# Attention block on one core: inverses of the softmax sums stored compactly and spread by loads, projection groups interleaved, and a new TensorE order

### Which function is being tuned?

```python
# x [2, 2048, 1024]; 32 query heads, 8 key/value heads (G = 4), head size 32
xn  = layernorm(x)                        # no weights, eps 1e-5
q, k, v = xn @ Wq.T, xn @ Wk.T, xn @ Wv.T # q, k rotated (RoPE)
s   = softmax(causal(q @ k.T / sqrt(32))) @ v @ Wo.T   # grouped heads, float32
g   = silu(xn @ (qw * sw).T + bias)       # qw: int32 weights of 8 bits
out = x + s * g
```

### Which lines change?

Three parts. In phase A the 22 groups come in a mixed order instead of all qk, then all v, then all gate. In phase B the order string of TensorE is another, with the maxima 83 instead of 118 entries ahead; and each block's sums, taken from one partition per head, are gathered into a tile of 128 x 16, inverted there by VectorE seven score steps after the block's end, and stored to a DRAM tensor of one row per head. In phase C the load of these inverses repeats each row over 32 partitions, and the reciprocal is gone.

```diff
-A_GROUPS = [("qk", k) for k in range(QK)] + [("v", t) for t in range(TT)] + [("gate", k) for k in range(2 * TT)]
+A_LAYOUT = "qk gate qk v qk gate qk gate qk v qk gate qk gate v qk gate qk v qk gate gate".split()
+A_GROUPS = [(kind, A_LAYOUT[:n].count(kind)) for n, kind in enumerate(A_LAYOUT)]
-RELOAD_AT = 3
+RELOAD_AT, INVERT_AT = 3, 7
-MAX_AHEAD = 118
+MAX_AHEAD = 83
-SMSMMMSSSMSMSMMSVSMSSMSVSSMMSMSSVSSMSUSSMSMUSMSMSVUUMSMSMSMVMSMMSSMSUSMSMSMMSVSMMSMSMSVMSSSVSMSM
+SSMMMSMSMSMMSMSMSMVMSMSSUSMSSVSMSSMSVSMSVMSMSMSUSMMSUUMMSSMSMVMSMMSSMSVSMSSMMSMSVSSMMSMSUSMMSMSS
...
+                        if s[0] == INVERT_AT:
+                            put(s[1], "invert", s[2])
+                        if s[0] == INVERT_AT + 1:
+                            put(s[1], "inverse", s[2])
...
-                        sp.dma_start(sum_dram[g // B, :, col], sraw[:, qb % 2, :]).then_inc(ctx_stored[qb % 2], 16)
+                        wait(sp, inverted, g * NQB + qb - 1)
+                        sp.dma_start(sums_in[:, qb % 2, :], sraw[0:P:DH, qb % 2, :]).then_inc(gathered[qb % 2], 16)
+                    if kind == "inverse":
+                        qb = s[0]
+                        wait(sp, inverted, g * NQB + qb + 1)
+                        col = slice(g % B * T + qb * TB, g % B * T + (qb + 1) * TB)
+                        sp.dma_start(inv_dram[g // B, :, col].rearrange("h (j i) -> h j i", j=DH),
+                                     rsum[:, qb % 2, :]).then_inc(inverse_stored[qb % 2], 16)
...
+                    if kind == "invert":
+                        qb = s[0]
+                        n = g * NQB + qb
+                        wait(dve, gathered[qb % 2], 16 * (n // 2 + 1))
+                        wait(dve, inverse_stored[qb % 2], 16 * (n // 2))
+                        nc.vector.reciprocal(rsum[:, qb % 2, :], sums_in[:, qb % 2, :]).then_inc(inverted, 1)
...
-                sp.dma_start(sraw[:, g, :], sum_dram[g, :, col]).then_inc(raw_in[g], 16)
+                sp.dma_start(inv[:, g, :], inv_dram[g, :, col].unsqueeze(1).broadcast_to([G, DH, TB])).then_inc(raw_in[g], 16)
...
-                nc.vector.reciprocal(sraw[:, g, :], sraw[:, g, :]).then_inc(inverted, 1)
-                dve.wait_ge(inverted, k + 1)
-                nc.vector.tensor_tensor(craw[:, g, :], craw[:, g, :], sraw[:, g, :], ALU.mult).then_inc(scaled, 1)
+                nc.vector.tensor_tensor(craw[:, g, :], craw[:, g, :], inv[:, g, :], ALU.mult).then_inc(scaled, 1)
```

More of the change, by code:

```diff
@@ L660 @@
 LOWEST = -3.3e38
-MAX_AHEAD = 118
+MAX_AHEAD = 83
 VALUES_BEHIND, SUMS_BEHIND = 0, 0
 TENSOR_ORDER = """
-SMSMMMSSSMSMSMMSVSMSSMSVSSMMSMSSVSSMSUSSMSMUSMSMSVUUMSMSMSMVMSMMSSMSUSMSMSMMSVSMMSMSMSVMSSSVSMSM
-SMSMSSVSMSMSMSUSMMSMSMSUSMMMSSVSSMVSSMMVSMUSMSMUUMSMSMMSMVSVSMSSMMSVSMSMSMSMSVSMSMMSSVSMSSVSMSMS
-MSVSSMSVSSMSMMSMSUMSMSMSMVSSMMSMVMSSMSMMUSMSMSUSMSSMMSUSMSMMSVSMUSMSSMMSMVMUMSMSSMVMSMMSSSMMSVMS
-MMVMSSMMSMSVMMSMVSMMSSMMSMVMSMSMMVMSMMVMMSSMSMVMSMSMVMSMVMMVMSMSMSVMMSMSVMMSMSVMSSUMMMVUUMUUUM
+SSMMMSMSMSMMSMSMSMVMSMSSUSMSSVSMSSMSVSMSVMSMSMSUSMMSUUMMSSMSMVMSMMSSMSVSMSSMMSMSVSSMMSMSUSMMSMSS
+VSSMMSMSSSUMSSMSMMSVSSMSMVSMSSMMSMUSSSMMMSVSMSMUSMSMSMVSUUMSMSSMMMVMMSSMMSVMSMSMSMMSVMSSMSMVSMSS
+VSSMMMSSVSSSVSSMSMSMMSUSMMSMSMSVMSMSMSVSMSSMUSUSSVSSMSUSMMMSSVMSUSMSSMVMUSMSSMMMVMSSMMVMMSSMSMVM
+MMSMVMMSSSMMVMMSMMMSVMSMSSVMMSSMSMVMSMSMSMSVMSMSMSMVMMSVMSMMSSSMSMVSMMVMMVSSMMVMSUMMMVMUUUUUMM
 """
@@ L704, in group_schedule @@
                             put(s[1], "store", s[2])
-                        if s[0] >= RELOAD_AT and s[2] == NQB - 1:
+                        if s[0] == INVERT_AT:
+                            put(s[1], "invert", s[2])
+                        if s[0] == INVERT_AT + 1:
+                            put(s[1], "inverse", s[2])
+                        if RELOAD_AT <= s[0] <= RELOAD_AT + NQB and s[2] == NQB - 1:
                             put(s[1], "reload", s[0] - RELOAD_AT)
-                    norms = [s for s in norms if s[0] < RELOAD_AT + NQB]
+                    norms = [s for s in norms if s[0] <= INVERT_AT]
             if x == "M":
@@ L730, in group_schedule, with phase_b @@
     return out
-def phase_b(nc, c, q_dram, k_dram, v_dram, ctx_dram, sum_dram, wo_pairs):
+def phase_b(nc, c, q_dram, k_dram, v_dram, ctx_dram, inv_dram, wo_pairs):
     sched = group_schedule()
@@ L758, in phase_b @@
         sraw = sb("sraw", [P, 2, TB], F32)
+        sums_in = sb("sums_in", [P, 2, G * TB // P], F32)
+        rsum = sb("rsum", [P, 2, G * TB // P], F32)
         p_max = [ps(f"p_max{i}", [P, TB], F32) for i in range(M_BANKS)]
@@ L770, in phase_b @@
         values_done, tile_added, sums_done = sem("values_done"), sem("tile_added"), sem("sums_done")
-        raw_done = sem("raw_done")
+        raw_done, inverted = sem("raw_done"), sem("inverted")
+        gathered = [sem(f"gathered{s}") for s in range(2)]
+        inverse_stored = [sem(f"inverse_stored{s}") for s in range(2)]
         merged = [sem(f"merged{s}") for s in range(2)]
@@ L833, in _ @@
             for s in range(2):
-                sp.wait_ge(ctx_stored[s], 32 * (NGROUP * NQB // 2))
+                sp.wait_ge(ctx_stored[s], 16 * (NGROUP * NQB // 2))
+                sp.wait_ge(inverse_stored[s], 16 * (NGROUP * NQB // 2))
         @block.gpsimd
@@ L914, in body @@
                         wait(act, values_done, g * N_V + step_of(qb, end) + 1)
-                        wait(act, ctx_stored[qb % 2], 32 * (n // 2))
+                        wait(act, ctx_stored[qb % 2], 16 * (n // 2))
                         nc.scalar.activation(craw[:, qb % 2, :], p_val[:, :], ACT.Copy).then_inc(raw_done, 1)
                         wait(act, sums_done, g * N_U + unit_of(qb, end) + 1)
+                        wait(act, gathered[qb % 2], 16 * (n // 2))
                         nc.scalar.activation(sraw[:, qb % 2, :], p_sum[:, :], ACT.Copy).then_inc(raw_done, 1)
@@ L1050, in _, with phase_c @@
             over_groups(body)
-def phase_c(nc, c, x, g_dram, ctx_dram, sum_dram, out):
+def phase_c(nc, c, x, g_dram, ctx_dram, inv_dram, out):
     wo = c["w_out"]
@@ L1060, in phase_c @@
         craw = sb("craw_in", [P, HKV, TB], F32)
-        sraw = sb("sraw_in", [P, HKV, TB], F32)
+        inv = sb("inv_in", [P, HKV, TB], F32)
         cx = sb("cx", [P, 2, 2, HKV, TB], F16)
@@ L1069, in phase_c @@
         stored = [sem(f"out_stored{t}") for t in range(TT)]
-        inverted, scaled, high_done, rest_done = sem("inverted"), sem("scaled"), sem("c_high"), sem("c_rest")
+        scaled, high_done, rest_done = sem("scaled"), sem("c_high"), sem("c_rest")
         group_done, gated, res_done = sem("c_group_done"), sem("gated"), sem("res_done")
@@ L1119, in scale_unit @@
             def scale_unit(nb, g):
-                k = nb * HKV + g
                 dve.wait_ge(raw_in[g], 32 * (nb + 1))
-                nc.vector.reciprocal(sraw[:, g, :], sraw[:, g, :]).then_inc(inverted, 1)
-                dve.wait_ge(inverted, k + 1)
-                nc.vector.tensor_tensor(craw[:, g, :], craw[:, g, :], sraw[:, g, :], ALU.mult).then_inc(scaled, 1)
+                nc.vector.tensor_tensor(craw[:, g, :], craw[:, g, :], inv[:, g, :], ALU.mult).then_inc(scaled, 1)
             def rest_unit(nb, g):
@@ L1184, in program @@
     ctx_dram = nc.dram_tensor("contexts", [HKV, P, NTOK], F32, kind="Internal").ap()
-    sum_dram = nc.dram_tensor("exp_sums", [HKV, P, NTOK], F32, kind="Internal").ap()
+    inv_dram = nc.dram_tensor("sum_inverses", [HKV, G, NTOK], F32, kind="Internal").ap()
     wo_pairs = nc.dram_tensor("wo_pairs", [P, 2, KC, E], F16, kind="Internal").ap()
@@ L1240, in program @@
         nc.disable_value_cache = True
-        phase_b(nc, c, q_dram, k_dram, v_dram, ctx_dram, sum_dram, wo_pairs)
+        phase_b(nc, c, q_dram, k_dram, v_dram, ctx_dram, inv_dram, wo_pairs)
         nc.disable_value_cache = False
-        phase_c(nc, c, x, g_dram, ctx_dram, sum_dram, out)
+        phase_c(nc, c, x, g_dram, ctx_dram, inv_dram, out)
 def kernel(**inputs):
```

### What does the profiler show before the change?

One profiled execution on the slowest core, in us unless ns is written; L12 is line 12 of the kernel. 1 busy time (PEld: TensorE's weight loads), 2 busy tenths in 40 slices (PEclk: granted clock), 3 DMA queues, 4 the chain that ended last, 5 costly groups with the idle time before them and its releaser, 6 DMA issues. The chain is left out here.

```text
span 3201.9 us, 83920 instructions
## 1 busy us (share of the span) xinstructions
PE 2903.7 (91%) x34400; PEld 1340.9 (42%) x34400; DVE 2445.2 (76%) x5449; ACT 1724.0 (54%) x3092; POOL 1298.5 (41%) x1211
## 2 busy tenths in 40 slices
PE   4499999899988999999999999999999998578888
PEld 3254444454441444444444444444444443233333
DVE  8657555765538889888898888888888881788885
ACT  3221222222220988898889888988898889100000
POOL 1010111001110866786678666866686668000000
PEclk7699999999995999999999999999999999788889
DMA  5212222122123344544453445344534444655552
GB/s 236 79 50 83 85 88 74 53 91 84 57 71 99 75 103 102 114 90 103 102 121 88 98 103 125 89 93 103 128 88 90 103 101 95 203 201 189 200 184 86
DMA packets 180484, 346.33 MB, mean 108 GB/s; under 512 B 56832, under 2 KB 101888, under 8 KB 167552
## 3 DMA queue, kind: packets, MB, share of 16 engines
q1 hardware_dynamic: 161664, 223.40, 22.2%
q0 software_dynamic: 13824, 100.67, 15.7%
q10 hardware_dynamic: 4608, 16.78, 1.3%
HBM read 143.13 MB, written 96.47 MB: 75 GB/s over the span
## 5 line engine op out<-in xcount | busy, mean ns | idle before, releaser
L908 ACT ACTIVATE prob<-p_sc,exp_scale 128x512 f32<-128x512 f32 (+3 forms) x2560 | 1389.9, 632 | 261.5 <-PE p_sc L1010 250.8
L943 DVE TENSOR_REDUCE mpart<-p_max 128x1 f32<-128x512 f32 x1536 | 958.0, 682 | 106.7 <-PE p_max L997 101.8
L997 PE MATMUL p_max<-ks,qs 96*32 96x512 f16 (+3 forms) x10240 | 853.2, 358 | 30.7 <-DMA qs<-q_pairs 17.2
L1010 PE MATMUL p_sc<-qs,ks 98*32 98x512 f16 (+3 forms) x10240 | 840.6, 349 | 8.5 <-ACT prob L908 7.1
L1025 PE MATMUL p_val<-prob,vs 128*32 128x512 f32 (+3 forms) x5120 | 582.6, 529 | 6.1 <-POOL prob L854 4.9
L946 DVE CUSTOM_DVE_ANT_0 p_max<-p_max,future 128x128 f32<-128x128 f32 (+3 forms) x1024 | 478.1, 515 | 94.5 <-PE p_max L997 93.7
L875 POOL TENSOR_TENSOR total<-prob 128x512 f32<-128x512 f32 x384 | 478.8, 1281 | 129.3 <-ACT prob L908 127.9
L875 POOL TENSOR_TENSOR psum<-prob 128x512 f32<-128x512 f32 x384 | 492.8, 1423 | 43.4 <-DMA total<-psum 36.6
L997 PEld LDWEIGHTS p_max<-ks,qs 96*32 96x32 f16 x10240 | 281.6, 96 | 488.2 <-DVE mpart L943 228.4
L1112 PE MATMUL out_acc<-w_out,cx 128*128 128x512 f16 x1536 | 362.5, 399 | 106.1 <-DVE cx L1128 106.1
L1010 PEld LDWEIGHTS p_sc<-qs,ks 98*32 98x32 f16 x10240 | 282.2, 95 | 412.1 <-ACT prob L908 256.9
(11 more groups left out here) (87 smaller groups left out, 1977.5 us busy)
## 6 DMA issues: line engine op xcount, KB each, us to landing
total<-psum POOLq DMA_DIRECT2D x96, 1024.0 KB, 7.9
qs<-q_pairs SPq DMA_DIRECT2D x192, 128.0 KB, 4.2
xin<-in_x SPq DMA_DIRECT2D x32, 512.0 KB, 5.0
q_pairs<-pair SPq DMA_DIRECT2D x64, 256.0 KB, 2.6
gate<-gout SPq DMA_DIRECT2D x64, 256.0 KB, 2.0
contexts<-craw SPq DMA_DIRECT2D x64, 256.0 KB, 2.2
exp_sums<-sraw SPq DMA_DIRECT2D x64, 256.0 KB, 3.7
sraw_in<-exp_sums SPq DMA_DIRECT2D x64, 256.0 KB, 3.1
```

The source lines that it names most:

```text
L908: nc.scalar.activation(prob[:, step % P_GEN, h, o:TB], p_sc[n % S_BANKS][:, o:TB], ACT.Exp, scale=c["exp_scale"][:, 0:1]).then_inc(exp_don ...
L943: nc.vector.reduce_max(into, bank[:, 0:TB], AX.X).then_inc(max_taken, 1)
L997: ins = nc.tensor.matmul(p_max[n % M_BANKS][w:w + DH, 0:width], qs[u][0:KD, qb, h, t * P + w:t * P + w + DH], ks[u][0:KD, cb * TB:cb * TB ...
L1010: ins = nc.tensor.matmul(p_sc[n % S_BANKS][w:w + DH, o:TB], ks[u][0:KS, kt * P + w:kt * P + w + DH], qs[u][0:KS, qb, h, o:TB], start=True, ...
```

### How long did it take before?

| | |
|---|---|
| time, median of 3 runs | 3203.47 us (3203.01 to 3204.48) |
| the profiled execution | 3203.67 us, span 3201.9 us |
| busy over the span | PE 2903.7, VectorE 2445.2, ScalarE 1724.0, GpSimd 1298.5 us |
| TensorE in 1290 to 1540 us (phase B) | 248.80 of 250 us busy, clock 1.00 |
| VectorE in the same stretch | 219.19 of 250 us busy |
| TensorE in 2800 to 3202 us (phase C) | 326.63 of 402 us busy, clock 0.88 |
| TensorE's wait at L572 in 130 to 920 us (phase A) | 48.2 us in 9 waits, the longest 7.1 us |

### Did it help?

Change in run time: +0.46%.

The changed kernel took 3220.17 us (median of 5 runs, 3217.06 to 3221.01) against 3204.48 us of the kernel before on the same chip: 1.0046 times the time, 95% interval 1.0031 to 1.0061. It is slower by about 16 us, where 129 us less were forecast. The profiled execution of it took 3220.16 us, span 3218.4 us.

What follows compares the result with a forecast made beforehand. VectorE was taken to set the pace in phase C and phase B's start, TensorE in phase B's 16 groups. Gains of 95 (C), 28 (A) and 6 (B) summed to 129 us: 3075 us, 3050 to 3105 in 8 of 10 cases.

Steps and rivals of the forecast that it cites:

- the step that failed: Phase B: new order with 35 maxima fewer ahead shortens the start by about 23 us; net gain 6 us.
- The half that was to return: Phase B: about half of the 23 us from the shorter start returns, as TensorE does those maxima later.
- The rival: Phase B: new order leaves TensorE waiting 9 us in each of 16 groups, time 3218 us; chance of slower 0.03.
- the 144 of the rival: Phase B: 144 us come back if TensorE waits 9 us in each of 16 groups.
- the reciprocals that go: Phase C: 64 reciprocals holding VectorE for 214.1 us are taken out; 468 us become about 370, gain near 95.
- a start paced by the loads: Phase C: allowance beside about 323 us of products, with block seams and slow first products, within about 370 us.
- the wait before the third transpose: Phase A: TensorE's wait once per block, 7.09 us in the block shown, should go; 28 of 48 us gained.
- one of some 3 us at the first transpose: Phase A: first transpose comes about 4 us earlier while its split ends unchanged; some 3 us a block come back.
- the 19.5 of before: Phase A: the split that the first transpose needs still ends 19.5 us after the block's start.

### Why was the prediction wrong?

**Phase B, the step that failed.** The prediction took phase B's new order for a shorter start and nothing else: 35 maxima fewer ahead of the first score, 23 us, of which half would return, and 5 us for the gather and the store, a net gain of 6 us. The wait that the order brings stood in the sum at nothing. The start did become shorter, by 17.0 us. But the maxima ahead are also the time in which a query block's row maximum travels from VectorE through a transpose and four transfers to the queries' tile. For the last of the four query blocks the new string leaves 19 entries for that instead of 92. In the wait that was read closely the way took 9.1 us from the last maximum read to the first score, and TensorE stood idle for the last 4.62 us of them. This happens once in each of the 16 groups, 75.8 us in all, and behind each wait TensorE's clock fell to 1.2 GHz for some microseconds.

That is the main cause of the outcome: the attention groups took 112.9 us more, where the net gain of 6 us was forecast. With the last block's scores made independent of that transfer, and the order, the transfers and all other work kept, the kernel took 3109.63 us, 110 us less, and the groups 109.2 us less: 75.6 us of idle time and 33.6 us of products at the lower clock. With the new order alone in the kernel before it took 3293.67 us, 86 us more than that kernel; with the old order in the changed kernel 3130.42 us, 90 us less than with the new one.

The half that was to return didn't. Without the waits the new order's start was 20 us shorter than with the old order, and the groups as long (1697.6 and 1698.1 us).

The Trainium skill, "TensorE: Matmul & The Clock Gate", Part 1, says that the throttled state is the default and that activity releases it; the rows agree, with a clock of 1.00 ahead of the idle 4.62 us and of 0.50 behind it.

**The rival was named and priced, but not looked for.** The prediction's own way to the other side was that the new order leaves TensorE waiting for 9 us in each of 16 groups, with a time of 3218 us. It was 7.1 us a group with the low clock behind the wait, 112.9 us in all, and 3220 us. That the times agree to 2 us is luck: the waits cost 31 us less than the 144 of the rival, and the other three stretches gained 33 us less than the 129 forecast. The rival got a chance of 0.03, for which the prediction gives no reason. TensorE's row of before (248.80 of 250 us busy) says that the old order leaves no such wait; it says nothing of a string that was not yet run. The order is a text that can be counted: last maximum of a block to its first score, in entries, against a way of some 9 us. The diff held both strings.

**Nor was it SyncE's queue.** Steps for the inverses stand in the same queue as the rows' transfers, and could have held them up. SyncE issued them 0.23 us after the transpose began, and the waits were as long (76.0 us) in the kernel before with the new order alone, which has no such steps.

**Phase C, right in kind and short by a third.** The prediction gave 95 us for the reciprocals that go and a start paced by the loads. The measured gain was 65.0 us. The mechanism was right, and its price nearly so, for a load that flows: with inverses that are repeated from one row over 128 partitions, phase C took 369.5 us instead of 474.0 in the kernel before, a gain of 104.5. What was missed is the shape of the new load, four rows with 32 copies each. Behind it SyncE's next issue took 3829 ns in the median, against 516 with the other shape and 433 in the kernel before; the whole kernel took 38 us more for it. The first block's eight units came 3.7 us apart on average, against 2.3 with the other shape. The Trainium skill, "DMA: Bandwidth & Descriptors", Rules for kernel authors, says that an outermost dimension smaller than 16 keeps a whole transfer on at most that many of the DMA engines. The gain of 38 us with the outermost dimension of 128 instead of 4 agrees with it; how many engines each load used no row here shows.

**Phase A, right in kind and half in size.** Forecast was a gain of 28 us: the wait before the third transpose goes, while one of some 3 us at the first transpose comes in. Measured were 14.4 us. The wait did move to the first transpose, but there it is 5.60 us, as in the block that starts at 234.14 us (start, us, what ran, idle before):

```profile
240.24 2.82 SPq L338 DMA_DIRECT2D xin<-in_x  x4
...
255.01 1.22 DVE L450 TENSOR_TENSOR xrest<-xn,xhigh 128x1024 f16<-128x1024 f32 x1
...
256.33 1.01 PE L573 MATMUL tp<-ident,xhigh 128*128 128x128 f16 x8 [5.60 <-issue]
```

TensorE comes to the transpose 16.6 us after the block's start, as the prediction's working has it. But the next block's input is requested 6.1 us after the start instead of 3.8, since six stores of the block before stand ahead of it on SyncE in that time instead of three, and the split ends 22.1 us after the start, where the prediction kept the 19.5 of before.

**The sum.** -14.4 for phase A, -17.0 for the start, +112.9 in the attention groups and -65.0 in phase C make +16.5 us, the difference of the two spans. The two things that the prediction left out are the wait of the rows (109 us) and the shape of the load (38 us). An estimate for a kernel with neither, from the 3109.63 us without the waits less those 38, is some 3071 us, near the 3075 forecast; no run has both, and terms that were too large (phase A) and too small (phases B's start and C) offset each other in it.

### What carries over to other kernels?

When a hand-made or searched order of one engine changes, count for every value that comes back to it over other engines how many entries lie between its last input and its first use, and hold that against the length of the way in the trace; a busy share near 100% belongs to the old order alone. One such wait per group costs more than its length, as the clock falls behind it: here 6.8 us for 4.7. And the shape of a load is part of its price: the load of four rows with 32 copies each held up the queue behind it, although it wrote no more bytes than the load of before.

### What did the runs show of the hardware?

The load of 256 KB that repeats four rows over 32 partitions each was slower than one of the same size that repeats a single row over 128: behind it the next issue on SyncE took 3829 instead of 516 ns. With one such load in each unit, the 22 us from phase C's first product on show 181 GB/s at a DMA share of 0.58, and 313 at 0.93 with the other shape (columns as in the windows above), first the changed kernel, then the run with one head's inverses:

```profile
2827.00:2849.00 22.00, 8.93 (x19) 1.82 (x20) 7.90 (x13) 3.78 (x7) 0.00 (x0) 0.50 0.58 181
```

```profile
2822.00:2844.00 22.00, 14.19 (x46) 4.52 (x47) 9.21 (x14) 3.83 (x7) 0.00 (x0) 0.76 0.93 313
```

With the slow shape the DMA engines were less busy in this stretch, not more, while transfers stood in line on SyncE.

A row maximum that goes from VectorE through a transpose and four small transfers back to TensorE took 9.1 us, from its last read at 1168.22 us to the score at 1177.31. Sixteen idle stretches of 4.6 to 5.4 us in an otherwise busy TensorE cost 109.2 us: 75.6 us of idle time, and 33.6 us more busy time with as many products at a mean clock of 0.98 instead of 1.00.
